# Ranks within a tile of edges counted by TensorE from one masked table for each group, and the attention vector read from PSUM

## What was changed

- The eight rank instructions of a group (`rank_of`) go. In their place one `compare` builds, for all eight tiles at once, a table `same` (is the source of edge e that of partition p?), and one `pairs_before` multiplies it by the mask `later`, which keeps, for edge e on the partition of the contracted axis, only later columns. TensorE sums that table with a constant matrix of ones (`many`) into the same PSUM region as the counts, so that `base` already holds the rank; the final addition becomes a copy.
- `att` lives in PSUM (`att_ps`) instead of SBUF.
- The two halves of a step on VectorE are separated (`outs`, `multiply`), and the one-hot tables of the next group are spread between them; `pick` moves from the third pair of tiles to the fourth.

```diff
-    att = e.sb("att", [P, 2, OUTJ])
-    before = e.sb("before", [P, P])
+    later = e.sb("later", [P, P], BF16)
+    many = e.sb("many", [P, NB], BF16)
+    src_g = [e.sb(f"src_g{q}", [P, G], I16) for q in TWO]
...
+    same = e.sb("same", [P, G, P], BF16)
+    earlier = [e.sb(f"earlier{q}", [P, G, P], BF16) for q in TWO]
...
+    att_ps = e.ps("att_ps", [P, 2, OUTJ])
...
+                pe.matmul(at_hi[:, j, :], earlier[q][:, j, :], many[:, :], start=True, stop=False,
+                          skip_group_check=True)
                 pe.wait_ge(saved, 1).then_inc(saved, -1)
                 ins = pe.matmul(at_hi[:, j, :], oh_loT[q][:, j * P:(j + 1) * P], upto[j % 2][:, :],
-                                start=True, stop=True)
+                                start=False, stop=True, skip_group_check=True)
...
+            def compare(q):
+                v.wait_ge(src_kept, 1).then_inc(src_kept, -1)
+                v.tensor_tensor(same[:, :, :], srow[q][:, :].rearrange("p (g e) -> p g e", e=P),
+                                src_g[q][:, :].unsqueeze(2).to_broadcast([P, G, P]),
+                                ALU.is_equal).then_inc(compared, 1)
...
+            def pairs_before(q):
+                v.wait_ge(compared, 1).then_inc(compared, -1)
+                v.tensor_tensor(earlier[q][:, :, :], same[:, :, :], later[:, None, :].to_broadcast([P, G, P]),
+                                ALU.mult)
...
-            def rank_of(q, j):
-                return v.scalar_tensor_tensor(
-                    junk_r[:, j, :], srow[q][:, j * P:(j + 1) * P], src_g[q][:, j:j + 1],
-                    before[:, :], ALU.is_equal, ALU.mult, accum_out=rank[:, j:j + 1])
...
-                rank_of(q, 2 * p)
+
+            def multiply(q, p):
+                tiles = slice(2 * p, 2 * p + 2)
                 v.wait_ge(out_made, 1).then_inc(out_made, -1)
                 v.sem_inc(z_free, 1)
-                v.tensor_tensor(prod[:, :, 0:OUTJ], prod[:, :, 0:OUTJ], att[:, 0:1, :].to_broadcast([P, 2, OUTJ]),
+                v.tensor_tensor(prod[:, :, 0:OUTJ], prod[:, :, 0:OUTJ], att_ps[:, 0:1, :].to_broadcast([P, 2, OUTJ]),
                                 ALU.mult)
                 v.tensor_tensor(prod[:, :, OUTJ:WIDE], rows[q][:, tiles, 0:OUTJ],
-                                att[:, 1:2, :].to_broadcast([P, 2, OUTJ]), ALU.mult).then_inc(multiplied, 1)
-                last = rank_of(q, 2 * p + 1)
-                if p == HALF - 1:
-                    last.then_inc(ranked, 1)
+                                att_ps[:, 1:2, :].to_broadcast([P, 2, OUTJ]), ALU.mult).then_inc(multiplied, 1)
...
                     outs(q, 0, it * (16 * G) + (16 * G if q else 16))
+                    dst_hot(1 - q)
+                    multiply(q, 0)
+                    low_hot(w0 + G, 1 - q)
                     dot(0)
                     outs(q, 1)
+                    compare(1 - q)
+                    multiply(q, 1)
+                    high_hot(w0 + G, 1 - q)
                     dot(1)
-                    dst_hot(1 - q)
-                    src_hots(w0 + G, 1 - q)
                     outs(q, 2)
+                    pairs_before(1 - q)
+                    multiply(q, 2)
+                    low_turned(1 - q)
+                    dot(2)
+                    outs(q, 3)
                     v.wait_ge(at_ready, 1).then_inc(at_ready, -1)
                     v.tensor_tensor(pick[:, :, :], oh_hi[q][:, :, :].rearrange("p b g -> p g b"), at_hi[:, :, :],
                                     ALU.mult).then_inc(picked, 1)
-                    dot(2)
+                    multiply(q, 3)
...
-                    outs(q, 3)
+                    dot(3)
...
-                    v.tensor_tensor(place[q][:, :], rank[:, :], base[:, :], ALU.add)
-                    dot(3)
+                    v.tensor_copy(place[q][:, :], base[:, :])
```

More of the change, by code:

```diff
@@ L700, in edge_pass @@
     upto = [e.sb(f"upto{q}", [P, NB]) for q in TWO]
-    junk_r = e.sb("junk_r", [P, G, P], BF16)
+    same = e.sb("same", [P, G, P], BF16)
+    earlier = [e.sb(f"earlier{q}", [P, G, P], BF16) for q in TWO]
     pick = e.sb("pick", [P, G, NB])
     products = net.products[:, :, :].rearrange("p b f -> p (b f)")
-    rank, base = e.sb("rank", [P, G]), e.sb("base", [P, G])
-    src_g = [e.sb(f"src_g{q}", [P, G]) for q in TWO]
+    base = e.sb("base", [P, G])
     place = [e.sb(f"place{q}", [P, G], U32) for q in TWO]
@@ L732, in edge_pass @@
     src_onehots, dst_onehot = (sem(x) for x in ("src_onehots", "dst_onehot"))
-    values_made = sem("values_made")
-    out_made, ranked, multiplied, dotted, picked, based = (
-        sem(x) for x in ("out_made", "ranked", "multiplied", "dotted", "picked", "based"))
+    values_made, att_kept = sem("values_made"), sem("att_kept")
+    out_made, src_kept, compared, multiplied, dotted, picked, based = (
+        sem(x) for x in ("out_made", "src_kept", "compared", "multiplied", "dotted", "picked", "based"))
     with nc.Block() as block:
@@ L743, in _ @@
             for n in TWO:
-                sp.dma_start(att[:, n, :].rearrange("p (h d) -> p h d", h=HEADS),
+                sp.dma_start(prod[:, 0, n * OUTJ:(n + 1) * OUTJ].rearrange("p (h d) -> p h d", h=HEADS),
                              a["att"][:, n * D:(n + 1) * D].partition_broadcast(P)).then_inc(weights_loaded, 16)
@@ L928, in dst_hot, with low_hot, high_hot, low_turned @@
                                 ALU.is_equal).then_inc(dst_onehot, 1)
-            def src_hots(w0, q):
-                v.tensor_copy(src_g[q][:, :], net.ends[:, bass.ds(w0, G), 0])
+            def low_hot(w0, q):
+                v.tensor_copy(src_g[q][:, :], net.ends[:, bass.ds(w0, G), 0]).then_inc(src_kept, 1)
                 v.tensor_tensor(oh_lo[q][:, :, :], values[:, :, :],
                                 net.lo_b[:, bass.ds(w0, G)].unsqueeze(1).to_broadcast([P, P, G]), ALU.is_equal)
+            def compare(q):
[3 more added lines that the diff above has]
+                                ALU.is_equal).then_inc(compared, 1)
+            def high_hot(w0, q):
                 v.tensor_tensor(oh_hi[q][:, :, :], values[:, 0:NB, :],
                                 net.hi_b[:, bass.ds(w0, G)].unsqueeze(1).to_broadcast([P, NB, G]), ALU.is_equal)
+            def pairs_before(q):
+                v.wait_ge(compared, 1).then_inc(compared, -1)
+                v.tensor_tensor(earlier[q][:, :, :], same[:, :, :], later[:, None, :].to_broadcast([P, G, P]),
+                                ALU.mult)
+            def low_turned(q):
                 v.tensor_scalar(oh_loT[q][:, :], lrow[q][:, :], net.part[:, 0:1], None,
                                 ALU.is_equal).then_inc(src_onehots, 1)
-            def rank_of(q, j):
-                return v.scalar_tensor_tensor(
-                    junk_r[:, j, :], srow[q][:, j * P:(j + 1) * P], src_g[q][:, j:j + 1],
-                    before[:, :], ALU.is_equal, ALU.mult, accum_out=rank[:, j:j + 1])
             def outs(q, p, scattered_before=None):
@@ L974, in _ @@
             v.wait_ge(values_made, 1)
-            v.tensor_scalar(before[:, :], net.iota[:, :], net.part[:, 0:1], None, ALU.is_lt)
+            v.tensor_scalar(later[:, :], net.iota[:, :], net.part[:, 0:1], None, ALU.is_gt)
+            v.memset(many[:, :], 1.0)
             v.memset(zero[:, :], 0.0).then_inc(zero_made, 1)
@@ L980, in _ @@
             dst_hot(0)
-            src_hots(0, 0)
+            low_hot(0, 0)
+            compare(0)
+            high_hot(0, 0)
+            pairs_before(0)
+            low_turned(0)
             v.wait_ge(weights_loaded, 16 * 4)
+            v.tensor_copy(att_ps[:, :, :].rearrange("p n f -> p (n f)"), prod[:, 0, :]).then_inc(att_kept, 1)
+            v.wait_ge(att_kept, 1)
+            v.sem_inc(ids_free, 1)
             with Loop(nc, v, GROUPS) as it:
@@ L999, in _ @@
                     v.tensor_reduce(base[:, :], pick[:, :, :], AX.X, ALU.add).then_inc(based, 1)
-                    outs(q, 3)
+                    dot(3)
                     v.tensor_copy(rows[q][:, :, OUTJ + HEADS:OUTJ + HEADS + 2], net.ends[:, bass.ds(w0, G), :])
                     v.wait_ge(based, 1).then_inc(based, -1)
-                    v.wait_ge(ranked, 1).then_inc(ranked, -1)
                     v.sem_inc(ids_free, 1)
-                    v.tensor_tensor(place[q][:, :], rank[:, :], base[:, :], ALU.add)
-                    dot(3)
+                    v.tensor_copy(place[q][:, :], base[:, :])
                     v.wait_ge(dotted, 1)
```

## What the kernel has to compute

```python
out_i = act(jnp.concatenate([x_i, edge_attr], -1) @ W).reshape(-1, HEADS, DIM)
out_j = act(jnp.concatenate([x_j, edge_attr], -1) @ W).reshape(-1, HEADS, DIM)
alpha = act((jnp.concatenate([out_i, out_j], -1) * att).sum(-1))
...
alpha = segment_softmax(alpha, i, N_NODES)
msg = out_j * alpha[:, :, None]
aggr = jax.ops.segment_sum(msg, i, num_segments=N_NODES)
```

## Baseline

| what | value |
|---|---|
| time, median of 3 runs | 13128.21 us (13123.15 to 13137.95) |
| time of the profiled execution | 13128.46 us, its span 13126.9 us |
| busy in the whole span | PE 7068.3, DVE 7211.1, ACT 3369.1, POOL 8375.2 us |
| gathers of the edge pass, L785 | x1624, 1641.7 us busy |
| scatters of the edge pass, L793 | x1624, 1766.8 us busy |
| head sums, L968 | x808, 980.8 us busy |

### Profiler output for the unedited kernel

One profiled execution on the slowest core, in us unless ns is written; L12 is line 12 of the kernel. 1 busy time (PEld: TensorE's weight loads), 2 busy tenths in 40 slices (PEclk: granted clock), 3 DMA queues, 4 the chain that ended last, 5 costly groups with the idle time before them and its releaser, 6 DMA issues. The chain is left out here.

```text
span 13126.9 us, 153826 instructions
## 1 busy us (share of the span) xinstructions
PE 7068.3 (54%) x27413; PEld 4884.8 (37%) x27413; DVE 7211.1 (55%) x15584; ACT 3369.1 (26%) x7048; POOL 8375.2 (64%) x8196
## 2 busy tenths in 40 slices
PE   5577777777777760045551298333333533333398
PEld 4344444444444430045550033333333333333343
DVE  6699999999999984367772002233232332232312
ACT  0255555555555541066661001000000100000000
POOL 1477777777777764877777500777777377777600
PEclk9898888888888885566665699555555755555598
DMA  1355555555555556056661286111111311111176
GB/s 22 91 159 159 157 157 158 158 157 159 157 157 157 156 140 13 10 167 182 181 181 39 81 293 229 27 27 27 27 27 27 133 27 27 27 27 27 24 257 229
DMA packets 1037373, 1462.82 MB, mean 111 GB/s; under 512 B 518430, under 2 KB 733950, under 8 KB 1011953
## 3 DMA queue, kind: packets, MB, share of 16 engines
q1 hardware_dynamic: 652002, 1075.95, 26.8%
q0 software_dynamic: 284800, 382.51, 12.3%
q10 hardware_dynamic: 100368, 2.41, 0.9%
HBM read 946.06 MB, written 512.36 MB: 111 GB/s over the span
## 5 line engine op out<-in xcount | busy, mean ns | idle before, releaser
L1530 POOL DMA_INDIRECT l2s_got<-rel_d,l2s_idx x3232 | 3073.8, 951 | 1902.7 <-POOLq L1527 1025.2
L1556 PE MATMUL l2s_ps<-l2s_got,l2s_oh 128*128 128x65 f32 (+1 forms) x6464 | 1473.3, 421 | 2619.4 <-PEq L1554 2619.4
L1556 PEld LDWEIGHTS l2s_ps<-l2s_got,l2s_oh 128*128 128x128 f32 x6464 | 1409.1, 331 | 2684.9 <-issue 2684.9
L873 PE MATMUL edge_z<-edge_w,edge_feats 128*128 128x512 f32 x3232 | 1970.9, 696 | 582.0 <-PEq L870 573.0
L1248 POOL DMA_INDIRECT count_d<-counts_list_val,counts_list_idx x1568 | 1817.8, 1159 | 503.4 <-issue 464.2
L1230 DVE TENSOR_TENSOR net_acc<-net_acc,l2s_ps 128x65 f32 (+1 forms) x3232 | 718.4, 222 | 2561.2 <-DVEq L1578 1695.6
L793 POOL DMA_INDIRECT rows_d<-edge_rows,edge_place x1624 | 1766.8, 1088 | 517.4 <-issue 494.3
L785 POOL DMA_INDIRECT edge_gath<-h_d,edge_idx x1624 | 1641.7, 1011 | 495.2 <-issue 461.0
L1361 PE MATMUL at_ps<-at_msg,at_oh 128*128 128x128 f32 x3520 | 748.9, 400 | 881.3 <-PEq L1357 858.0
L828 ACT ACTIVATE edge_soft<-edge_z 128x1024 f32<-128x1024 f32 x808 | 827.3, 1024 | 1122.9 <-ACTq L839 1052.6
L876 PE MATMUL edge_z<-edge_products,edge_oh_dstT 128*128 x3232 | 1096.3, 425 | 0.0
(11 more groups left out here) (374 smaller groups left out, 9984.0 us busy)
## 6 DMA issues: line engine op xcount, KB each, us to landing
at_rows<-rows_d SPq DMA_DIRECT2D x444, 528.0 KB
count_d<-edge_zero SPq DMA_DIRECT2D x202, 994.0 KB
l1s_cnt<-count_d SPq DMA_DIRECT2D x49, 1600.0 KB, 6.4
ch_cnt<-count_d SPq DMA_DIRECT2D x49, 1600.0 KB, 6.4
rel_d<-l2t_out SPq DMA_DIRECT2D x100, 768.0 KB, 3.3
l1s_cnt<-count_d SPq DMA_DIRECT2D x49, 1536.0 KB, 6.1
ch_cnt<-count_d SPq DMA_DIRECT2D x49, 1536.0 KB, 6.1
edge_drow<-loc_d SPq DMA_DIRECT2D x203, 256.0 KB
```

Of the source, the lines that this page charges most:

```text
L873: pe.matmul(z[p % 2][:, t, :], feats[q][:, j * P:(j + 1) * P], w[:, :], start=True, stop=False, skip_group_check=True)
L1530: pool.indirect_dma_start(out=got[r][:, j, 0:cols], out_offset=None, in_=table, in_offset=bass.IndirectOffsetOnAxis(ap=idx[i][:, k:k + 1], ...
L1556: ins = pe.matmul(ps[q][:, j, 0:wide], oh[q][:, j, :], got[r][:, j, 0:wide], start=True, stop=True)
```

## A guess before measuring

The prediction took GpSimd's DMAs, VectorE close behind, to bound the edge pass: 21.7 - 20.6 = 1.1 us, times 202 groups, less a little for new waits, about 210 us, to 12,920 us (8 in 10: 12,840 to 13,050).

## Timing with the edit

The edit cost 0.77% of the run time.

The changed kernel takes 13227.52 us (median of 8 runs, 13224.39 to 13241.43), the kernel before 13126.36 us in its 8 runs: a ratio of 1.0077, 95% interval 1.0066 to 1.0088. It is slower by 101 us.

What follows compares the result with a forecast made beforehand.

Steps and rivals of the forecast that it cites:

- GpSimd's 16 indirect DMAs fill the 21.7 us of a group, so it ends last: Edge pass: each DMA takes 1.05 us plus 0.305 us of issue; GpSimd and VectorE both bound the stage, GpSimd ending last.
- GpSimd's own need, 20.6 us: Edge pass: what GpSimd's 16 DMAs need a group after the change, 20.1 us without collisions plus about a third of them.
- "a little" for new waits: Edge pass: unsized deduction for new waits from the gain of 1.1 us a group times 202 groups.
- A third of the collisions stays: GpSimd DMAs beginning under VectorE products of two SBUF operands take 1.32 us; of 1.6 us a group, about a third stays.
- VectorE ends near 19.6 us busy: VectorE, per group: from 20.6 us busy it loses 2.6 us of ranks and gains 1.4 to 1.9 us.
- the two prices given: VectorE, per group: `compare` and `pairs_before` together cost 1.4 us at the bf16 table's price, or 1.9 us if `compare` is slower.
- The eight short matmuls take 1.6 us of TensorE, most of them ahead of a wait: TensorE, busy 16.1 us a group, gets eight short matmuls, some 1.6 us by an estimate, mostly ahead of a wait.
- The way to the other side: Later `pick`, extra matmuls and later-freed `z` chain TensorE, ScalarE, VectorE: 22 us a group, 13,190 us; chance of slower 0.06.

## Looking back

### Why the prediction was wrong

The main cause of the measured outcome is the order of VectorE's instructions. The changed kernel builds two one-hot tables of the next group (`dst_hot`, `low_hot`) ahead of the second pair's outputs. So VectorE releases the PSUM buffer `z` of the second pair at 6.31 us of a group and not at 5.56 us, and that release stands in a loop through TensorE (fourth pair, a count), ScalarE (copy, Ln of the third pair, the next group's feature copies), TensorE again (the next group's first pair), ScalarE (Exp, Ln) and back to VectorE, which sets the group: the softplus came last in all 129 groups looked at. A group took 22.18 us instead of 21.67 us, times 202 groups 103 us, of 101 us measured. With those tables behind the release (`compare` and `high_hot` moved with them) and every instruction of the change kept, the time fell from 13,228 us (1.0077 of before) to 13,120 us (0.9991 of before).

Step by step:

- **GpSimd's 16 indirect DMAs fill the 21.7 us of a group, so it ends last.** That GpSimd had no gap but the issue time was read rightly. But the step from there to the time failed: the prediction took GpSimd's own need, 20.6 us, as the new length of the group, less "a little" for new waits. With `att` in PSUM alone, which relieves GpSimd and moves nothing else, the group went from 21.67 to 21.40 us and the kernel gained only 50 us (0.9962 of before), though GpSimd then needed 20.9 us: VectorE's own work and its waits for the softplus stood 0.3 us behind GpSimd. A sign of it was there: VectorE, busy for 95% of the stretch, still waited 84 us in 2500 us for a softplus. Of the 1.6 us by which the changed kernel's group exceeds the predicted one (22.18 against 20.6 us), 1.0 us are this step: GpSimd needed 16 x (1.02 + 0.305) = 21.2 us. The other 0.6 us are the next one.
- **A third of the collisions stays (0.5 us a group of 1.6 us).** The mechanism was right, the term was mis-sized: 1.13 us stayed. The products with `att` cost DMAs 1.10 us before and 0.04 us after, but `compare` and `pairs_before` brought 0.62 us. Their 1.9 us of work cost more a microsecond than the products' 5.5 us, and the eight ranks, 2.8 us of the work that was taken away, had cost them only 0.03 us. So the share of VectorE's two-operand time was no measure of the delay.
- **VectorE ends near 19.6 us busy.** 19.9 us; `compare` on int16 took 1.21 us, the dearer of the two prices given. Right in kind, and worth nothing: the idle time took it back.
- **The eight short matmuls take 1.6 us of TensorE, most of them ahead of a wait.** 1.6 us (179.2 us in 113 groups). They cost the changed kernel nothing: with each issued twice it took 1.0069 of before, against 1.0077. TensorE waited for `z` ahead of the fourth pair in any case.
- **The way to the other side: the later `pick`, the matmuls and the later release of `z` make a chain of 22 us.** The chain through the three engines was named, at 13,190 us, and given 6 chances in 100; it is what happened, at 13,228 us. Of its parts only the release of `z` did it, and in part for another reason. The instruction right behind the outputs, as `compare` in the second pair, doesn't hold the release: VectorE gives the first pair's at 1.42 us of the group in both kernels, with a rank of 0.35 us there or with `dst_hot` of 0.75 us, and the second pair's went out 0.20 us after the start of a `compare` of 1.21 us. What holds it is what stands ahead of the next pair's outputs. With `pick` back in its old place the time was 1.0075 of before.

The kernel with the tables behind the release ends level with the one before and not below it, though its DMAs would let GpSimd do a group in 16 x (1.026 + 0.305) = 21.3 us. The softplus comes last there in all 133 groups, and TensorE starts the fourth pair without a wait for `z`, so a loop through TensorE and ScalarE without this release sets its 21.6 us. What stays open is how much of that the eight matmuls are, since they were doubled only where TensorE had room for them. Open too is how much of the gain came from the earlier release and how much from the filled wait ahead of the third pair.

TensorE's clock has a part in the difference that wasn't separated. Its first pair of a group began at the lower clock level in every group of the changed kernel and in 94 of 134 of the kernel before. From the moment at which that pair may start to its Exp it took 5.2 us against 5.0 us, 0.2 of the 0.5 us a group. It can't be the whole: with `pick` back in the third pair this stretch was 5.0 us again, and the group was as long as in the changed kernel.

### What to carry to other kernels

In a pipeline over several engines, price a reordering by the moment at which each buffer is released, not by the busy time of the engine. An engine that is busy 90% of the time (VectorE in the changed kernel) can still have a loop through it that ends last, and filling its idle gaps with work for the next round is harmful where that work stands ahead of a release. When one engine shows no gaps, look for how far behind it the next limit lies (the small waits of the others show it), since relieving the first gains no more than that distance: here 0.3 us of 21.7 us. A change that was slower as a whole may hold a part that is faster: here the constant operand moved to PSUM was worth 50 us alone.

### What the runs showed of the hardware

- A constant operand read from PSUM instead of SBUF took the mean delay of GpSimd's indirect DMAs under that product from 0.25 to 0.30 us down to at most 0.03 us, and the product itself got no slower (0.676 us, before 0.693 us).
- The delay depended on where in the VectorE instruction a DMA began. In the kernel before, those that began 0.1 to 0.2 us into the first product with `att` lost 0.41 us on average (66 DMAs), those at 0.5 to 0.6 us 0.02 us (21). With the tables behind the release, 36 DMAs that began in the first 0.1 us of `compare`, which lasts 1.21 us, lost 1.27 us each.
- `compare`, `is_equal` of int16 operands over 128x1024, took 1.21 us, and the bf16 instructions of the same size 0.69 us.
- In the changed kernel TensorE's first pair of each group begins at the lower of its two clock levels, in 131 of 131 groups: its first matmul takes 1.19 us there and 0.67 us at the full clock. In the kernel before it did so in 94 of 134. The windows view of the changed kernel:

```profile
3005.00:3017.00 12.00, 10.34 (x49) 6.45 (x48) 9.94 (x15) 5.61 (x14) 8.98 (x10) 1.00 0.61 167
```

```profile
3020.20:3023.50 3.30, 3.24 (x5) 1.85 (x6) 3.30 (x5) 0.98 (x2) 2.38 (x4) 0.50 0.27 68
```

The granted clock is 1.00 (2.4 GHz) in the body of a group and 0.50 (1.2 GHz) behind the 2.68 us that TensorE stood idle before 3020.26 us; two 128x512 matmuls and their share of the queue took 2.05 us there and 1.06 to 1.10 us at the full clock. In 65 of the 129 groups the whole first pair ran at the low level, and such a group took 22.69 us; in the other 64 the clock came back during the pair, and a group took 21.69 us. So the low clock is part of the loop, and whether it lasts through the pair is worth 1.0 us a group.
